# A graph layer's gathers and scatters: the plain DMAs between them move from GpSimd's list to SP's

**Trace summary.** The page is one execution under the profiler, slowest core; times in us unless marked ns, Lnnn a source line. Parts: engine busy times, 40 slices in busy tenths (PEclk is TensorE's granted clock), DMA queues, the critical chain, the costliest instruction groups (busy, mean ns, idle before and its releaser), DMA issues.

```text
span 1583.8 us, 26916 instructions
## 1 busy us (share of the span) xinstructions
PE 1177.5 (74%) x6932; PEld 898.7 (57%) x6932; DVE 1343.1 (85%) x4833; ACT 1108.9 (70%) x2805; POOL 1200.3 (76%) x1239
## 2 busy tenths in 40 slices
PE   1677777778788788888888888888888888882001
PEld 1344444445455677767777776776777777761000
DVE  7999999999998589999999999999999999980003
ACT  3777777777777568788787888878888888861001
POOL 7777777777777777777777777677777777777775
PEclk9999999998999779999999999999999999985555
DMA  6455555555554444455444544445433444331110
GB/s 150 107 159 158 159 159 159 159 159 159 159 143 147 109 117 127 138 163 157 138 138 142 167 150 138 148 146 167 132 117 130 149 155 130 104 125 58 44 44 18
DMA packets 101474, 210.98 MB, mean 133 GB/s; under 512 B 28594, under 2 KB 40855, under 8 KB 95211
## 3 DMA queue, kind: packets, MB, share of 16 engines
q1 hardware_dynamic: 56432, 136.41, 27.6%
q0 software_dynamic: 44976, 73.86, 17.6%
HBM read 110.55 MB, written 103.51 MB: 135 GB/s over the span
## 4 chain that ended last, share of the span: by engine, by line
POOL 74%; issue 22%; DMA 1%; DVE 1%; PE 0%; ACT 0%; POOLq 0%; SPq 0%; ACTq 0%; DVEq 0%
POOL G L496 48%; POOL out L539 24%; POOL ends L508 1%; POOL G L531 1%; DMA ends<-G 1%; DMA G<-edge_rows 0%; DMA xf<-in_x,dstg 0%; PE v_ps L800 0%; DMA srci<-in_src 0%; ACT L975 0%; DVE DX L1383 0%; DVE frec L1384 0%; POOL DX L552 0%; POOL out L563 0%; DVE hid L1412 0%
## 5 line engine op out<-in xcount | busy, mean ns | idle before, releaser
L539 POOL DMA_INDIRECT out<-G,scati x392 | 400.6, 1022 | 124.8 <-issue 118.5
L496 POOL DMA_INDIRECT G<-in_x,srci x392 | 383.7, 979 | 121.5 <-issue 119.2
L496 POOL DMA_INDIRECT G<-in_x,dstg x392 | 382.7, 976 | 119.4 <-issue 119.1
L821 ACT ACTIVATE DO<-DX,dnm 128x64 f32<-128x64 f32 x800 | 195.7, 334 | 0.0
L1080 DVE SCALAR_TENSOR_TENSOR DO<-DO,drs,bp_b 128x64 f32<-128x64 f32 x800 | 164.3, 281 | 0.0
L676 PEld LDWEIGHTS tp<-wq_s,DO 65*128 65x128 f32 x784 | 108.6, 208 | 68.3 <-ACT DO L866 44.1
L676 PE MATMUL tp<-wq_s,DO 65*128 65x128 f32 x784 | 118.7, 299 | 30.6 <-ACT DO L866 30.2
L598 PE MATMUL tp<-ident,aug_s 128*97 128x128 f32 x392 | 78.6, 332 | 63.1 <-DVE aug_s L1177 59.1
L1298 DVE TENSOR_TENSOR_SCAN rec<-factors,hid 128x256 f32<-128x256 f32 x196 | 120.1, 675 | 5.5
L598 PE MATMUL tp<-ident,z 128*128 128x128 f32 x400 | 70.3, 309 | 62.5 <-DVE z L1113 62.5
L598 PEld LDWEIGHTS tp<-ident,z 128*128 128x128 f32 x400 | 53.1, 157 | 104.4 <-DVE z L1113 57.6
(11 more groups left out here) (279 smaller groups left out, 3160.9 us busy)
## 6 DMA issues: line engine op xcount, KB each, us to landing
states<-rec SPq DMA_DIRECT2D x49, 528.0 KB
X<-ends SPq DMA_DIRECT2D x49, 512.0 KB
DX<-in_x SPq DMA_DIRECT2D x48, 512.0 KB, 6.8
ends<-G POOLq DMA_DIRECT2D x24, 1024.0 KB
out<-OUTS SPq DMA_DIRECT2D x96, 256.0 KB
XD<-ends SPq DMA_DIRECT2D x49, 256.0 KB
edge_rows<-OUTE SPq DMA_DIRECT2D x49, 256.0 KB, 2.7
G<-edge_rows POOLq DMA_DIRECT2D x24, 512.0 KB, 3.9
```

What stands on the lines that cost most here:

```text
L496: pool.indirect_dma_start(G[:, b % GR * XT + t, :], None, x, bass.IndirectOffsetOnAxis(ap=table[:, j:j + 1], axis=0))\
L539: pool.indirect_dma_start(out, bass.IndirectOffsetOnAxis(ap=scati[:, j:j + 1], axis=0), G[:, g * XT + t, :], None, bounds_check=last_row, ...
L821: ins = act.activation(DO[d % DR][:, t, :], DX[d % DR][:, t, :], ACT.Relu, bias=dnm[d % 2][:, t:t + 1])
```

**Starting point.**

- median of 3 runs: 1586.69 us (1584.06 to 1587.82)
- profiled execution, its own time: 1585.53 us
- its span: 1583.8 us
- GpSimd (POOL) busy: 1200.3 us, 76%
- VectorE (DVE) busy: 1343.1 us, 85%
- ScalarE (ACT) busy: 1108.9 us, 70%
- TensorE (PE) busy: 1177.5 us, 74%
- chain that ended last: POOL 74%, issue 22%, DMA 1%, DVE 1%
- GpSimd's gathers: 784, 766.4 us busy
- GpSimd's scatters: 392, 400.6 us busy

**Computes.**

```python
h = relu(layernorm(x))                       # x: 100000 x 64 f32
# one attention layer over 50000 edges, sorted by dst; 2 heads of 64
n1 = layernorm(h, ln1_g, ln1_b)
q, k, v = n1 @ Wq + bq, n1 @ Wk + bk, n1 @ Wv + bv
e = edge_attr_32 @ We                        # 50000 x 32 -> 50000 x 128
alpha = sum(q[dst] * (k[src] + e), -1) / 8   # per head
a = segment_softmax(alpha, dst)
agg = segment_sum(a[..., None] * (v[src] + e), dst)
o = agg @ Wp + bp + h
o = gelu(layernorm(o, ln2_g, ln2_b) @ W1 + b1) @ W2 + b2 + o
out = x + o                                  # 100000 x 64
```

**Change tried.** The stores of gathered pairs (`keep_pair`) and the fetches of rows to scatter (`fetch_rows`) go from GpSimd's list to SP's, with the waits that they had or ones that stand for them. In the node phase a store of a pair stands after every second tile. In the edge phase the stores stand after fixed steps, one in 2.2 steps; the fetches of pairs 0 to 3 stand at steps 23 to 26, and the later ones mostly 10/9 step apart. For this SP's two loops over the edge steps are unrolled. A pair's rows go to the next quarter of `G` (`(p + 1) % GR`). GpSimd's waits between gathers, for the pair's store two before, are kept. The last small computation's gathers stand before the last three pairs of scatters, not the last two.

```diff
@@ -305,6 +305,8 @@
         ea_main = eattr[0:PF * EPP, :].rearrange("(p t) c -> p t c", t=EPP)
         ea_last = eattr[PF * EPP:E, :].rearrange("(p t) c -> p t c", p=1)
 
+        NP = (B + 1) // 2
+        NODE_PAIRS = NB // 2
         ECUT = PF // 16 * 16
         LCUT = LASTP // 16 * 16
 
@@ -338,6 +340,16 @@
                     else:
                         ob = out[bass.ds(d * ROWS, ROWS), :].rearrange("(p j) c -> p j c", j=NT)
                         sp.dma_start(ob[:, t], tiles(OUTS[:, c, :])).then_inc(stored[c], 16)
+
+            def keep_pair(p):
+                a, z = 2 * p, min(2 * p + 2, B)
+                listed = sum(min(2 * q + 2, B) - 2 * q for q in range(p % 2, p + 1, 2))
+                sp.wait_ge(gathered[p % 2], 16 * XT * listed)
+                if p:
+                    sp.wait_ge(ends_stored, 16 * p)
+                g = a % GR * XT
+                sp.dma_start(ends[:, a * XT:z * XT, :], G[:, g:g + (z - a) * XT, :])\
+                  .then_inc(ends_stored, 16)
 
             def load_ends(b, par, pair, first=False):
                 sp.wait_ge(ends_stored, 16 * pair + 16)
@@ -426,8 +438,13 @@
                 load_nodes(d)
             for d in range(NB - DR):
                 load_nodes(d + DR)
+                if d == 0:
+                    keep_pair(0)
                 store_nodes(d)
+                if d % 2:
+                    keep_pair(d // 2 + 1)
             store_nodes(NB - 4)
+            keep_pair(NODE_PAIRS - 1)
             for b in range(2):
                 load_ends(b, b, b // 2, first=True)
                 load_attributes(b, b, first=True)
@@ -451,19 +468,34 @@
             load_ends(2, 0, 1)
             load_attributes(2, 0)
             load_ends(3, 1, 1)
-            step(0, 0, 2, rows=False)
-            step(1, 1, 2, rows=False)
-            CUT = FULL_EA - 3
-            with sp.Fori(1, CUT // 2) as k:
-                step(2 * k, 0, k + 2)
-                step(2 * k + 1, 1, k + 2)
-            for s in range(CUT // 2 * 2, CUT // 2 * 2 + 2):
-                step(s, s % 2, (s + 4) // 2, full=s + 3 < FULL_EA)
-            with sp.Fori(CUT // 2 + 1, (B - 5) // 2) as k:
-                step(2 * k, 0, k + 2, full=False)
-                step(2 * k + 1, 1, k + 2, full=False)
+            def fetch_rows(p):
+                g, n = (p + 1) % GR, min(2 * p + 2, B) - 2 * p
+                sp.wait_ge(rows_stored, 16 * (2 * p + n))
+                if p >= GR:
+                    sp.wait_ge(scattered[g], 16 * 2 * ET * (p // GR))
+                else:
+                    sp.wait_ge(ends_stored, 16 * (NP - 2 + min((p + 1) // 2, 2)))
+                sp.dma_start(G[:, g * XT:g * XT + n * ET, :],
+                             edge_rows[:, 2 * p * ET:(2 * p + n) * ET, :]).then_inc(rows_in[g], 16)
+
+            keep_at = {11 * (p - NODE_PAIRS) // 5: p for p in range(NODE_PAIRS, NP - 2)}
+            LAST = 11 * (NP - 2 - NODE_PAIRS) // 5
+            keep_at.update({LAST: NP - 2, LAST + 1: NP - 1})
+            fetch_at = {LAST - 1: (0,), LAST + 1: (1, 2), LAST + 2: (3,)}
+            for p in range(GR, NP):
+                at = min(max(LAST + 3 + 10 * (p - GR) // 9, 2 * p + 4), B + 1)
+                fetch_at[at] = fetch_at.get(at, ()) + (p,)
+            for s in range(B - 5):
+                step(s, s % 2, (s + 4) // 2, full=s + 3 < FULL_EA, rows=s >= 2)
+                for p in fetch_at.get(s, ()):
+                    fetch_rows(p)
+                if s in keep_at:
+                    keep_pair(keep_at[s])
             for s in range(B - 5, B + 2):
-                step(s, s % 2, (s + 4) // 2, x=s + 4 < B, ea=s + 3 < B, full=False, targets=s < B, states=s < B)
+                step(s, s % 2, (s + 4) // 2, x=s + 4 < B, ea=s + 3 < B, full=False,
+                     targets=s < B, states=s < B)
+                for p in fetch_at.get(s, ()):
+                    fetch_rows(p)
 
 
         @block.gpsimd
@@ -482,8 +514,6 @@
             pool.iota(rowbase[:, :], [[0, 1]], base=-1, channel_multiplier=B,
                       allow_small_or_imprecise_dtypes=True).then_inc(built, 1)
 
-            NP = (B + 1) // 2
-
             def gather_block(b):
                 for t in range(XT):
                     table, j = (srci, b * ET + t) if t < ET else (dstg, b * ET + t - ET)
@@ -491,48 +521,26 @@
                         pool.wait_ge(srcs_listed, 3 * 16)
                     if b == 0 and t == ET:
                         pool.wait_ge(dsts_listed, 3 * 16)
-                    if b % 2 == 0 and t == ET and b:
-                        keep_pair(b // 2 - 1)
                     pool.indirect_dma_start(
                         G[:, b % GR * XT + t, :], None, x,
                         bass.IndirectOffsetOnAxis(ap=table[:, j:j + 1], axis=0))\
                         .then_inc(gathered[b // 2 % 2], 16)
 
-            def keep_pair(p):
-                a, z = 2 * p, min(2 * p + 2, B)
-                listed = sum(min(2 * q + 2, B) - 2 * q for q in range(p % 2, p + 1, 2))
-                pool.wait_ge(gathered[p % 2], 16 * XT * listed)
-                if p:
-                    pool.wait_ge(ends_stored, 16 * p)
-                g = a % GR * XT
-                pool.dma_start(ends[:, a * XT:z * XT, :], G[:, g:g + (z - a) * XT, :])\
-                    .then_inc(ends_stored, 16)
-
             for b in range(B):
                 if b >= GR and b % 2 == 0:
                     pool.wait_ge(ends_stored, 16 * (b // 2 - 1))
                 gather_block(b)
-            keep_pair(NP - 1)
 
             for c in range(NCH):
                 pool.wait_ge(stored[c], 16 * (NB + 1))
-            pool.wait_ge(ends_stored, 16 * NP)
             pool.wait_ge(tabled, 1)
             last_row = pool.to_reg(N - 1)
 
             def pairs_size(p):
                 return min(2 * p + 2, B) - 2 * p
 
-            def fetch_rows(p):
-                g, n = p % GR, pairs_size(p)
-                pool.wait_ge(rows_stored, 16 * (2 * p + n))
-                if p >= GR:
-                    pool.wait_ge(scattered[g], 16 * 2 * ET * (p // GR))
-                pool.dma_start(G[:, g * XT:g * XT + n * ET, :],
-                               edge_rows[:, 2 * p * ET:(2 * p + n) * ET, :]).then_inc(rows_in[g], 16)
-
             def scatter_rows(p):
-                g = p % GR
+                g = (p + 1) % GR
                 pool.wait_ge(rows_in[g], 16 * (p // GR + 1))
                 for t in range(pairs_size(p) * ET):
                     j = 2 * p * ET + t
@@ -541,10 +549,8 @@
                         G[:, g * XT + t, :], None, bounds_check=last_row, oob_is_err=False)\
                         .then_inc(scattered[g], 16)
 
-            fetch_rows(0)
-            for p in range(1, NP - 1):
-                fetch_rows(p)
-                scatter_rows(p - 1)
+            for p in range(NP - 3):
+                scatter_rows(p)
 
             pool.wait_ge(state_stored[0], 16 * (B // 2 + 1))
             pool.wait_ge(state_stored[1], 16 * (B // 2))
@@ -556,15 +562,14 @@
             pool.indirect_dma_start(xf[:, :], None, x,
                                     bass.IndirectOffsetOnAxis(ap=dstg[:, 0:1], axis=0))\
                 .then_inc(f_in, 16)
-            scatter_rows(NP - 2)
-            fetch_rows(NP - 1)
-            scatter_rows(NP - 1)
+            for p in range(NP - 3, NP):
+                scatter_rows(p)
             pool.wait_ge(f_row, 1)
             pool.indirect_dma_start(out, bass.IndirectOffsetOnAxis(ap=fixi[:, 1:2], axis=0),
                                     frow[:, 5, :], None, bounds_check=N - 1, oob_is_err=False)\
                 .then_inc(f_out, 16)
             for g in range(GR):
-                pool.wait_ge(scattered[g], 16 * ET * sum(pairs_size(p) for p in range(g, NP, GR)))
+                pool.wait_ge(scattered[g], 16 * ET * sum(pairs_size(p) for p in range((g - 1) % GR, NP, GR)))
             pool.wait_ge(f_out, 16)
 
 
```

**After the run.** New time over old: 0.9747, so faster.

| | before | after |
|---|---|---|
| median | 1586.2 us (4 runs, 1584.06 to 1587.82) | 1545.92 us (4 runs, 1545.21 to 1546.61) |
| profiled execution, span | 1583.8 us | 1543.5 us |
| GpSimd busy | 1200.3 us | 1170.8 us |
| VectorE busy | 1343.1 us | 1345.1 us |

The ratio is 0.9747, 95% interval 0.973 to 0.9764: the changed kernel is 40 us faster, in the trace 40.3 us.

What follows compares the result with a forecast made beforehand. GpSimd was taken to bound the kernel from first gather to last scatter. Plain DMAs 44.5 us, handover 8 and last fetch 3 sum to 55, so 1586.7 - 55 = 1532; with 1 us of stall 1533 us, from 1526 to 1546.

Steps and rivals of the forecast that it cites:

- What bounds the kernel: Whole kernel: GpSimd bounds it from its first gather to its last scatter and hardly ever waits for data.
- The price of a plain DMA on GpSimd: GpSimd's list: 25 stores at 0.88 us and 25 fetches at 0.90, each with 0.3 us of issue, 44.5 us saved.
- The waits: Between last gather and first scatter 8 us of waits for landings go, and about 3 us at the last fetch.
- SP keeps up: Edge phase: the edge chain has over 100 us to spare, so SP's 20 or 30 us of delay cost nothing.
- The one tight place named: Edge step 0, about 569 us: its store frees a buffer gathers need at about 573 us; likeliest stall 1 us.
- The strongest way to the other side: SP's list late at every pair, GpSimd stalling 2 us or more each, likewise scatters: about 1590 us; chance of slower 0.03.

**Why the prediction was right in its direction and 13 us too hopeful.**

The prediction was 1533 us, from 1526 to 1546, by a gain of 55 us less 1 us for a stall; the kernel was measured at 1545.92 us, 40 us faster. It is faster because 50 plain DMAs, 29.2 us of busy time, and 9.9 us of waits left GpSimd's list, which sets the end of this kernel.

**What bounds the kernel: right.** GpSimd's list of DMAs sets the end of the kernel before from the first gather to the last scatter: the chain that ended last is 74% GpSimd's and 22% issue. What left the list came off the end almost one for one: 29.2 us of busy time and 9.9 us of waits, out of 40.3 us in the trace. The other way round, 98 plain DMAs added to the list among the scatters took the end back by 49 us, though nothing read their data.

**The price of a plain DMA on GpSimd: wrong, and this is the main miss.** The sum gave each of the 50 stores and fetches its 0.58 or 0.59 us and another 0.3 us of issue, 44.5 us in all. The 0.3 us is an average that was read from the indirect DMAs' row and put on every instruction. It stands only ahead of indirect DMAs: before the change 1171 of the 1176 gathers and scatters have it, and none of the plain ones. A store at 97.15 us starts as the gather before it ends, and the next gather starts 0.31 us after the store, as it would have behind the gather. Nothing that the change takes away had such a gap, so the term was 29.2 us, and 44.5 - 29.2 = 15.3 us of the forecast were never there. This alone takes the forecast gain of 54 us, stall included, to 38.7; all else that was off comes to 1.6 us in sum. The 98 plain DMAs added to the changed kernel show the same: 58.4 us of busy time and no more issue gaps. The idle time has to be read form by form; the page before lists issue time beside the indirect groups, and a query for GpSimd's groups by form puts no issue beside either plain one.

**The waits: right.** The forecast had 8 us at the handover from gathers to scatters and 3 us at the last fetch. In the trace of the kernel before the waits at the handover are 1.9 + 3.1 + 3.3 = 8.3 us and the one for the last fetch 2.7; with 0.3 us elsewhere 11.3 us went, and the 1.4 us of a stall came in their place. With all DMAs left on GpSimd and only the first and last fetch issued earlier, the kernel took 1574.99 us, 9.9 us less. So this part didn't need the move to SP.

**SP keeps up: right.** The forecast gave the edge chain over 100 us of room. SP waited 91.0 us for scatters to free a quarter of the buffer and 71.0 us for gathers, and the last row store still went out at 1439.6 us, against 1439.9. With the 98 extra DMAs it waited 270.6 us for scatters and the last row store came at 1465.7 us, 26 us later, and GpSimd's list, whose last scatter started at 1584.1 us, set the end all the same. The one tight place named was SP's store of a pair after edge step 0, needed at about 573 us, for which 1 us was set aside. It is the one stall that the trace has, in the timeline of SP and then of GpSimd after the change:

```profile
566.12 0.37 SPq L351 DMA_DIRECT2D ends<-G  x1
```

```profile
570.84 0.94 POOL L524 DMA_INDIRECT G<-in_x,dstg  x1 [0.30 <-issue]
573.13 0.95 POOL L524 DMA_INDIRECT G<-in_x,srci  x1 [1.36 <-DMA ends<-G]
```

This small stall has a side that the forecast didn't name. The chain that ended last, from the page of the changed kernel:

```profile
POOL 48%; PE 19%; issue 16%; ACT 12%; DVE 2%; SPq 1%; DMA 1%; POOLq 0%; DVEq 0%
```

Up to 566 us it now runs through the node phase and the first edge steps, mostly on TensorE and ScalarE, and only from 573 us on through GpSimd. So the gathers ahead of that place are no longer what bounds the kernel: a further cut among them would only lengthen the stall, unless step 0's store came earlier too. No run here tries it.

**The strongest way to the other side**, an SP list so late that GpSimd stalls 2 us at every pair: it didn't come about. GpSimd stalled once, for 1.4 us.

**Left out of the sum, and nearly even:** the indirect DMAs themselves changed their length. The gathers were busy 7.0 us less and the scatters 6.4 us more. In the gather stage this hid the wrong price: from the first gather to the last it gained 19.3 us, close to the 24 x 0.88 = 21 us that the forecast's price gives, but by 24 x 0.58 = 14 us of stores and 7 us of shorter gathers, less the stall. That is luck. In the scatter stage both errors pointed the same way, and it gained 9.2 us where the forecast's terms give about 24 (23 fetches at 0.90 and 3 us of waits).

**By halves.** With only the stores on SP the kernel took 1562.18 us, and with only the fetches 1566.66 us, against 1584.88: 22.7 and 18.2 us, in sum 40.9. So 15 us were not lost by moving both, since the sum would show it to some 5 us, and not by late fetches of SP either, since no scatter waits for a fetch in either kernel that has them on SP.

The Trainium skill, "DMA: Bandwidth & Descriptors", section "SWDGE vs HWDGE vs iDMA", puts plain transfers on SP or ScalarE and irregular ones on GpSimd. This case agrees, with 29.2 us for 50 of them, because SP had time and GpSimd had none. The Trainium skill's "Perfetto Trace Analysis", section "DMA Instruction — SWDGE (GPSIMD)", says that the end shown for such an instruction is the end of writing its descriptors and not of moving the data. The trace agrees: the fetches took 0.592 us of GpSimd each and landed 3.9 us after the issue at the median, and what they cost the list was the 0.592.

**What to carry to other kernels.**

Price an instruction that leaves an in-order list by its busy time and the idle time listed ahead of its own form, never by the list's average gap; one timeline of a few instructions around one of them settles it. Split the gain of such a move into what the instructions cost and what their order cost, since the second part (here 10 of 40 us) can be had without moving anything. Then look for the first place where the new issuer arrives just in time: here it was one place in 25, and it cost 1.4 us.

**What the runs showed of the hardware that was not expected.**

An indirect DMA of GpSimd has no fixed length. Most scatters took 0.97 us, some up to 1.47 in the kernel after and 1.74 in the kernel before. Their sum over 392 ran from 400.6 us (before) to 407.0 us (after), with 404.2 with only the stores on SP, 405.1 with only the fetches, 402.1 with all on GpSimd in the new order, and 400.8 with the 98 more. For the 784 gathers the sums were 766.4 us (before), 767.6 (only the fetches on SP) and 762.7 (all on GpSimd), but 759.4, 758.5 and 760.0 us where the stores were SP's. About 1 us of that is the gather right behind each store, 0.98 us instead of 0.94; the cause of the rest stays open. Against lengths all at the median (0.947 and 0.974 us) the gathers and scatters of the kernel after are 17 and 25 us longer, an estimate from these sums: together as much as the change gained.

The long ones come in step with VectorE's work. Of the 326 scatters of the kernel after that start while edge steps run, up to 1445 us, 63 took over 1.1 us; of the 66 behind, one did, at 1484 us, and it lies over a VectorE instruction of 1.26 us. The timeline after, in one edge step:

```profile
1128.07 0.97 POOL L547 DMA_INDIRECT out<-G,scati  x1 [0.30 <-issue]
...
1129.34 1.40 POOL L547 DMA_INDIRECT out<-G,scati  x1 [0.30 <-issue]
1129.81 0.16 DVE L1249 COPY cw<-den 128x2 f32<-128x2 f32 x1
1129.88 0.17 DVE L1251 TENSOR_TENSOR cws<-cw,rs 128x16 f32<-128x16 f32 x1
1130.01 0.20 DVE L1254 TENSOR_TENSOR_SCAN den<-cw 128x18 f32<-128x18 f32 x1
1130.24 0.18 DVE L1258 TENSOR_SCALAR rden<-den 128x18 f32<-128x18 f32 x1
```

The scatter of 1.40 us lies over a string of small VectorE instructions, the one of 0.97 us doesn't. In the whole trace 21 scatters meet the COPY of L1249 in their first 0.97 us, and 20 of them took over 1.1 us; 23 meet another small COPY, that of L1274, and none did. So it is some places of the step and not VectorE's work as such. A scatter and its gap take 1.28 us, so 14 of them 17.9 us, about an edge step (17.4 us); a stream of scatters alone then tends to meet the same instructions again, and plain DMAs between them would shift it. That may be in part why the changed kernel has the largest sum of these six; in part its scatters also start earlier, so that 326 of them run beside edge steps, where the kernel before had 300. Neither was tried by itself. The Trainium skill, "SBUF — State Buffer", section "SBUF: two separate sides", has VectorE and GpSimd sharing a port pair, so that some VectorE instructions shut GpSimd out while it writes descriptors. The trace has the coincidence, 1.40 against 0.97 us and 20 of 21, and no run here separates such a lock from another cause, so it stays argued.
